# A token scatter with four semaphores, earlier routing, and filler matmuls in one more gap

**Profiler page.** The page is one execution under the profiler, slowest core; times in us unless marked ns, Lnnn a source line. Parts: engine busy times, 40 slices in busy tenths (PEclk is TensorE's granted clock), DMA queues, the critical chain, the costliest instruction groups (busy, mean ns, idle before and its releaser), DMA issues. The chain is left out here.

```text
span 817.0 us, 14797 instructions
## 1 busy us (share of the span) xinstructions
PE 745.0 (91%) x4802; PEld 566.8 (69%) x4803; DVE 406.2 (50%) x807; ACT 331.7 (41%) x885; POOL 218.3 (27%) x216
## 2 busy tenths in 40 slices
PE   7889999999999969999999399999999999999960
PEld 6767676967686747679999367676767677676740
DVE  3767879697888766666954222121222212121214
ACT  1232556366546645563233013434343333434324
POOL 5772212143034003002066402121212212121223
PEclk9997999999999999999999699999999999999985
DMA  9963250505050730051032479522212121221116
GB/s 292 238 149 59 49 140 8 107 2 146 0 106 6 215 72 11 6 206 60 28 104 86 96 241 308 167 31 33 32 32 39 26 39 26 38 31 33 26 15 210
DMA packets 60489, 71.76 MB, mean 88 GB/s; under 512 B 15264, under 2 KB 49952, under 8 KB 59552
## 3 DMA queue, kind: packets, MB, share of 16 engines
q1 hardware_dynamic: 47968, 57.03, 25.9%
q0 software_dynamic: 7152, 9.34, 7.0%
q10 hardware_dynamic: 5328, 4.85, 2.3%
HBM read 45.57 MB, written 25.11 MB: 87 GB/s over the span
## 5 line engine op out<-in xcount | busy, mean ns | idle before, releaser
L1818 PE MATMUL ps<-we,hT 128*128 x624 | 142.8, 382 | 2.5 <-ACT hT L806 2.5
L1818 PEld LDWEIGHTS ps<-we,hT 128*128 128x128 f32 x624 | 119.7, 192 | 35.5 <-issue 20.8
L1798 PE MATMUL ps<-we,xT 128*128 x312 | 140.9, 594 | 0.3 <-issue 0.3
L1321 DVE COPY hp<-ps 128x512 f32<-128x512 f32 x78 | 50.3, 686 | 155.1 <-PE ps L1798 155.1
L1094 DVE TENSOR_REDUCE mx<-ps 128x4 f32<-128x512 f32 (+1 forms) x128 | 103.6, 819 | 21.2 <-PE ps L1616 19.9
L806 ACT ACTIVATE hT<-ps,b1T 128x128 f32<-128x128 f32 x312 | 84.8, 382 | 51.9 <-PE ps L1809 51.8
L1798 PEld LDWEIGHTS ps<-we,xT 128*128 128x128 f32 x312 | 56.2, 190 | 56.6 <-issue 56.5
L604 ACT ACTIVATE xT<-ps 128x256 f32<-128x256 f32 x39 | 14.9, 383 | 172.5 <-PE ps L1781 172.5
L717 ACT ACTIVATE pT<-ps 128x256 f32<-128x256 f32 x128 | 49.2, 384 | 71.1 <-PE ps L1632 60.9
L1616 PE MATMUL ps<-k_stack,q_stack 96*128 96x256 f32 (+1 forms) x256 | 72.4, 368 | 5.5 <-DVE mx L1094 3.0
L583 POOL CAST yidx<-meta 128x1 int32<-128x1 f32 x39 | 7.2, 184 | 235.9 <-ACT yw L815 235.9
(11 more groups left out here) (238 smaller groups left out, 1109.4 us busy)
## 6 DMA issues: line engine op xcount, KB each, us to landing
we<-in_w SPq DMA_DIRECT2D x16, 1024.0 KB, 9.0
k_stack<-k_rows SPq DMA_DIRECT2D x24, 256.0 KB, 4.8
slot_rows<-attn SPq DMA_DIRECT2D x1, 4992.0 KB, 26.2
xs<-slot_rows ACTq DMA_DIRECT2D x37, 128.0 KB, 2.1
k_rows<-k_s SPq DMA_DIRECT2D x16, 256.0 KB, 2.6
q_stack<-q_rows SPq DMA_DIRECT2D x48, 64.0 KB, 5.5
x_raw<-in_xT SPq DMA_DIRECT2D x4, 512.0 KB, 5.3
XW<-in_x SPq DMA_DIRECT2D x4, 512.0 KB, 9.0
```

The costliest lines, as they stand in the source:

```text
L1321: last = nc.vector.tensor_copy(hp[:, c * 512:(c + 1) * 512], ps[:, 2 + c, :])
L1798: m = nc.tensor.matmul(ps[:, 2 + c, :], xT[:, q, k, :], w[:, bass.ds(e, 1), k * HID + c * 512:k * HID + (c + 1) * 512].rearrange("p o n -> ...
L1818: m = nc.tensor.matmul(ps[:, 6, 0:D], hT[:, c, :], w[:, bass.ds(e, 1), KD * HID + c * D:KD * HID + (c + 1) * D].rearrange("p o n -> p (o n)"),
```

**Starting point.**

| what | us |
|---|---|
| median of three runs | 817.57 |
| the profiled execution | 818.71 |
| its span | 817.0 |
| TensorE busy in the span | 745.0 (91%) |
| scatter, first to last of 32 (from 406.92 to 461.56) | 54.6 |
| wait ahead of the copy of the second gates inside it | 1.91 |
| TensorE busy from 390 to 452 / from 452 to 466 / from 550 to 780 | 62.0 of 62 / 0.84 of 14 / 230.0 of 230 |
| granted TensorE clock from 452 to 466 / from 466 to 474 | 0.65 / 0.77 |
| granted TensorE clock from 300 to 310 | 0.66 |
| 48 matmuls of a shared output at full clock / the last ones, after the wait | 5.92 / 7.39 |

**Task.**

```python
x = layernorm(x + attention(x))
x = layernorm(x + block_sparse_attention(x, ctx))
logits = xf @ gate_w + gate_b                  # xf: 2048 rows of 256
top_w, top_i = top_k(logits, 2)
gw = softmax(top_w)
combine = (gw[:, :, None] * one_hot(top_i, 8)).sum(axis=1)
for e in range(8):
    out += combine[:, e:e + 1] * (gelu(xf @ w1[e] + b1[e]) @ w2[e] + b2[e])
shared = gelu(xf @ ws1 + bs1) @ ws2 + bs2
x = layernorm(x + out + shared)
```

**Change tried.** The scatter uses four semaphores in turn, so up to four scatters are in flight, and counts the 32 of them through. The copy of the second gates over the first ones is made in two halves, each as soon as the first-expert rows of that half have landed, two scatters ahead of its use (first half before scatter 14 of the first round, second half before scatter 6 of the second). On VectorE the split of chunk 4 and the output of chunk 1 move from ahead of the routing's second part to behind it. In the glue of the last attention body TensorE gets 14 filler matmuls of 128x512 after `turn_out` and 12 after the turn of `attn`; their results are not used.

```diff
+WARM_T = 14
...
-        xs_in, yw_sent, st_sent = ([sem(f"s_{n}{q}") for q in range(2)]
-                                            for n in ("xs_in", "yw_sent", "st_sent"))
+        xs_in, yw_sent = ([sem(f"s_{n}{q}") for q in range(2)]
+                                            for n in ("xs_in", "yw_sent"))
+        st_sent = [sem(f"s_st_sent{q}") for q in range(4)]
...
-            for q in range(2):
-                sp.wait_ge(st_sent[q], 16 * 2 * T // P // 2)
+            for q in range(4):
+                sp.wait_ge(st_sent[q], 16 * 2 * T // P // 4)
...
-            for k in range(2):
+            HALF_ROWS = T // P // 2
+
+            def second_gates(h):
+                rows = slice(h * HALF_ROWS, (h + 1) * HALF_ROWS)
+                nc.gpsimd.tensor_copy(XW[:, rows, D + 1], r1["g2"][:, rows]).then_inc(s["gate_set"], 1)
+
+            for n in range(2 * T // P):
+                k, t = n // (T // P), n % (T // P)
+                if t == HALF_ROWS - 2 and k:
+                    second_gates(1)
+                if t == 2 * HALF_ROWS - 2 and not k:
+                    second_gates(0)
                 if k:
-                    for q in range(2):
-                        pool.wait_ge(st_sent[q], 8 * T // P)
-                    nc.gpsimd.tensor_copy(XW[:, :, D + 1], r1["g2"][:, :]).then_inc(s["gate_set"], 1)
-                    pool.wait_ge(s["gate_set"], 1)
-                for t in range(T // P):
-                    if t >= 2:
-                        pool.wait_ge(st_sent[t % 2], 8 * k * T // P + 16 * (t // 2))
-                    pool.indirect_dma_start(
-                        out=slot_rows, out_offset=bass.IndirectOffsetOnAxis(ap=slot_tab[:, t, k:k + 1], axis=0),
-                        in_=XW[:, t, :], in_offset=None).then_inc(st_sent[t % 2], 16)
+                    pool.wait_ge(s["gate_set"], 1 + t // HALF_ROWS)
+                if n >= 4:
+                    pool.wait_ge(st_sent[n % 4], 16 * (n // 4))
+                pool.indirect_dma_start(
+                    out=slot_rows, out_offset=bass.IndirectOffsetOnAxis(ap=slot_tab[:, t, k:k + 1], axis=0),
+                    in_=XW[:, t, :], in_offset=None).then_inc(st_sent[n % 4], 16)
...
             h_split(2)
-            x_split(4)
-            y_out(1)
...
             nc.vector.tensor_copy(r1["m2"][:, :], r1["g1"][:, :]).then_inc(s["table_ready"], 1)
+            x_split(4)
+            y_out(1)
...
                 if c is not None:
                     turn_out(c, a)
+                    if n is None:
+                        keep_clock(WARM_T)
...
                     turn(2, lambda r: attn[:, r, :], "at_ps")
+                    if n is None:
+                        keep_clock(WARM // 2)
```

**After the run.** Change in run time: -1.4%.

The kernel takes 806.75 us after the change (median of four runs, 803.77 to 807.08) against 817.45 us before, a ratio of 0.9859 with a 95% interval of 0.9828 to 0.9891. The profiled executions have spans of 805.3 and 817.0 us.

A forecast was written before the change was run, and what follows sets the result against it. TensorE bounds the kernel nearly everywhere, but the scatter sets its handover to the expert tiles. Scatter 6.5, routing 2.6 and fillers 1.5 sum to 10.6 us, perhaps 0.5 us more for clock: 806.5 us, range 803 to 811.

The forecast's parts named there:

- the scatter 6.5: GpSimd's 32 scatters: nearly all of 6.6 us of waits and most of 1.9 us go, less about 1 us; 6.5 us.
- the earlier routing: VectorE's split of chunk 4 and output of chunk 1 move behind the routing, so the scatter starts 2.6 us sooner.
- the filler matmuls: Last glue: 24 matmuls fall from 4.53 to 3.0 us; less 0.5 us of overrun, with a quicker turn, 1.5 us.
- TensorE's clock at the handover: Where TensorE turns to the expert tiles: perhaps 0.5 us of clock gained from the shorter wait there.
- a second copy: Copy of the second gates on GpSimd: making two copies was to cost about 1 us, taken off the scatter's gain.
- the wait at the handover: TensorE's wait of 13.16 us before its first gathered rows for the expert tiles: to shrink by 9.1 to about 4 us.
- The way to be slower that it named: Four scatters choke the queue, each 0.5 us longer on GpSimd, and fillers delay the attention; chance of slower 0.02.
- The 823 us: Kernel time forecast if each of 32 scatters took 0.5 us more and no wait went.
- their saved drain: GpSimd's wait ahead of the copy of the second gates: most of its 1.9 us was to go.
- the overrun of 0.5 us: Last glue: 12 fillers take 2.9 us in a gap of 2.46 us; 0.5 us taken off the fillers' gain.

**Why the prediction was right.**

The forecast was 806.5 us and the measured median 806.75 us, against 817.45 us before. The main cause of the gain is the number of scatters in flight. Before, GpSimd waited for the scatter two back: 15 waits of 10.7 us in all, and 1.9 us more ahead of the copy of the second gates; the 32 scatters took 54.6 us, and TensorE stood still for 13.16 us until their rows could be loaded. With four in flight they take 46.3 us and TensorE waits 3.29 us. Putting back two semaphores alone brought the kernel from 806.75 to 816.29 us; putting four into the kernel before, with nothing else of the change, brought it from 817.88 us (the median of the kernel before on the same chip) to 811.43 us, a ratio of 0.9922 (0.9893 to 0.995). A third pair, with a single copy of the second gates in both, took 814.99 us at a depth of two and 806.34 us at four (0.9963 and 0.9874 of the kernel before). So in three pairs the depth is worth between 6.4 and 9.5 us, of a gain of 10.7 us.

**How close the forecast came is partly luck.** It summed 10.6 us from three terms (the scatter 6.5, the earlier routing 2.6, the filler matmuls 1.5) and added perhaps 0.5 us for TensorE's clock at the handover. In the traces they were 8.30, 2.63 and 1.88 us, less 1.05 us behind the last scatter, with 0.56 us behind the first turn that has another cause than the forecast gave it; these add up to more than the 10.7 us by which the medians differ. The interval of the ratio is some 2.6 us to either side, ten times the miss of 0.25 us. What was right without luck is the path: the scatter holds the handover, its waits go away with more in flight, and the expert stage passes the shift on (342.7 and 343.1 us from the first expert matmul to the end).

**Why four are enough.** In the trace after, a scatter lands 2.4 to 4.7 us after its start, 3.0 us in the median (the longest in any trace with four is 4.8 us); with two in flight again and all else as after, the median is 2.7 us and the longest 4.3 us. At its fastest GpSimd starts one every 1.26 us (0.96 of work and 0.30 between). Two of these periods, 2.52 us, are less than the usual landing, so at a depth of two GpSimd waits nearly every second time, and a late landing stops it at once. Four periods, 5.04 us, are more than the longest landing seen. So the pace goes over from the landing to GpSimd itself: in five traces with four in flight the scatter took 46.3 to 47.0 us, in three with two 52.8 to 58.1 us. Three periods, 3.78 us, lie between the median and the longest; no kernel with three in flight was run. What makes the time at a depth of two vary so much isn't shown. The Trainium skill, "DMA: Bandwidth & Descriptors", section "Anatomy of one DMA — SWDGE (gpsimd) path", puts a fixed cost of about 2.0 us on such a DMA and says that most of it is the confirmation of the write, which fits a wait that more DMAs in flight can hide. The trace's least time from start to landing, 2.4 us, is near that figure, though it counts from GpSimd's instruction, which takes 0.96 us itself.

**The scatter's size was too small in the prediction.** It gave the scatter 6.5 us (nearly all of 6.6 us of waits for the scatter two back and most of 1.9 us ahead of the copy of the second gates, less 1 us for a second copy), and 8.30 us were measured between the two traces. The two half copies took GpSimd 0.43 us, 0.22 us more than the one copy of 0.21 us before, instead of the 1 us added, and the gaps went down to the floor altogether. The 54.6 us before are one trace's; with two in flight others took 52.8 and 58.1 us, so the difference of 1.8 us to the forecast is within what such a scatter varies by. The other way, the prediction let the stretch from the end of the last scatter to TensorE's first turn stand as it was; it was 4.05 us before and 5.10 us in the trace after. The difference lies in the landing of the last scatter: from its end to the issue of the load of `xs` 1.88 us passed before and 2.97 us after. It isn't a fixed price of the depth: of the four other traces with four in flight three have 3.90 to 3.99 us and one 4.63 us for the stretch. The two errors leave 7.25 us where 6.5 us were forecast, and the wait at the handover came to 3.29 us instead of about 4.

**The way to be slower that it named didn't occur.** It was that four in flight make each scatter 0.5 us longer on GpSimd; the 32 took 36.8 us of GpSimd's time against 36.6 us before. The 823 us given for it are also too low for its own condition, that no wait goes: they are the forecast's sum of 10.6 us plus 16 us, and without the scatter's 6.5 us in that sum it would be 829.5 us.

**The half copies were wrongly credited.** The prediction counted their saved drain as part of the gain. With a single copy behind the landing of the whole first round, and four in flight, the kernel took 806.34 us, as good as with the halves within 0.4%, and its scatter 46.59 us against 46.34. With the routing late as well, one copy and halves had the same 46.99 us. GpSimd does stand for 1.79 us and the copy takes 1.09 us, but its 32 scatters took 34.3 us of its time instead of 36.8. What the halves save was lost again to longer instructions, those that meet VectorE's subtractions (below); so the credit belongs to the semaphores.

**Earlier routing** (VectorE splits an activation chunk and writes a shared output behind the routing, not ahead of it) was forecast at 2.6 us and gave 2.63 us up to the first scatter; without it the kernel took 809.26 us, 2.5 us more. It holds because VectorE's delayed split ends at 403.05 us, before TensorE's next turn of a chunk at 403.29 us, and that work of TensorE goes on with no gap.

**The fillers** (unused matmuls that keep TensorE busy in two gaps of the last attention body) were forecast at 1.5 us. In five traces with them, the stretch from the turn of `attn` to that of the routing mask takes 88.55 to 88.60 us, in three without them 90.44 to 90.54 us: 1.9 us. The 24 matmuls behind them ran at the full clock (3.04 us, not 4.53; granted 1.00 from 302 to 306 us, not 0.56), the turn took 1.09 us, not 1.61, and the overrun of 0.5 us that the prediction took off can't be seen in the sum. The measured times alone don't show it: without the fillers the median was 806.79 us, and the interval of its ratio is 0.4% to either side. The fillers don't hold up the work behind them: the first 14 end 0.47 us before the rows of `attn` come, and from the turn of `attn` to the 24 matmuls there are 3.68 us with the 12 fillers between, where the kernel before had 4.06 us.

**The clock at the handover** was a "perhaps 0.5 us". The 48 matmuls behind the first turns took 6.85 us instead of 7.39 (granted clock 0.86 and 0.78), but this isn't bought by the shorter wait: over the eight traces they took 5.99 us after a wait of 2.08 us, 8.27 after 3.04, 6.85 after 3.29, 8.17 after 5.44, 7.46 after 5.46, 7.52 after 8.77, 7.39 after 13.16 and 8.24 after 13.93.

**What to carry to other kernels.**

Compare the time from a DMA's start to its landing with the issuing engine's own period: if the number in flight is at least the longest landing over the period, the issuer sets the pace, and more in flight can't shorten gaps that are already at their least (0.30 us here). Whether fewer would do, by the median landing, wasn't tried here. Before splitting a copy or a drain, ask whether the depth already hides it. For a step worth a quarter of a per cent, compare a stretch between two fixed instructions over several traces; the stretches on TensorE and VectorE repeated here within 0.1 us where whole executions of one kernel differ by 3 to 9 us. Not every stretch repeats so well: the scatter with two in flight took 52.8 to 58.1 us, and there one trace isn't enough.

**What the runs showed of the hardware.**

**A scatter instruction of GpSimd that starts during VectorE's subtraction lasts until 0.8 us after the subtraction's end.** The least time of a scatter is 0.96 us, but in the trace after those that start while VectorE subtracts two operands in SBUF take up to 1.67 us (start, duration, engine, operation):

```profile
426.73 1.23 DVE L861 TENSOR_TENSOR h_s<-h_full,h_s 128x1024 fp32r<-128x1024 f32 x1
...
427.12 1.67 POOL L582 DMA_INDIRECT slot_rows<-XW,slot_tab  x1 [0.30 <-DMA slot_rows<-XW,slot_tab]
...
428.59 1.23 DVE L861 TENSOR_TENSOR h_s<-h_full,h_s 128x1024 fp32r<-128x1024 f32 x1
429.09 1.56 POOL L582 DMA_INDIRECT slot_rows<-XW,slot_tab  x1 [0.30 <-DMA slot_rows<-XW,slot_tab]
...
430.95 0.96 POOL L582 DMA_INDIRECT slot_rows<-XW,slot_tab  x1 [0.30 <-issue]
```

Both end 0.83 us after the subtraction that was running when they started (427.96 and 429.82 us). The eight traces have 256 scatters, at different offsets to VectorE's work. Of the 51 that start with 0.2 us or more of such a subtraction left, 48 end 0.82 to 0.85 us behind it, whatever is left of it, and the other three, each the first scatter of its trace, 1.1 us behind it; none of the 160 scatters that meet no such subtraction takes more than 1.24 us. Scatters that start 0.2 to 0.65 us ahead of one take 1.01 to 1.45 us. One that starts just ahead of it isn't held, as with two in flight and one copy:

```profile
409.50 0.96 POOL L577 DMA_INDIRECT slot_rows<-XW,slot_tab  x1 [1.64 <-DMA slot_rows<-XW,slot_tab]
409.51 1.24 DVE L856 TENSOR_TENSOR h_s<-h_full,h_s 128x1024 fp32r<-128x1024 f32 x1
```

An estimate of what is left in this: 32 scatters of 0.96 us would be 30.7 us, where the trace after has 36.8, so about 6 us of the scatter are such growth, most of it beside the subtractions. With one copy of the second gates and four in flight, GpSimd was draining and copying at this point of the chunk instead, and four of its scatters took 1.5 us or more where the trace after has seven; that is where its 2.5 us come from in the main. The Trainium skill, "SBUF — State Buffer", section "SBUF: two separate sides", says that GpSimd is locked out of the pair of SBUF ports that it shares with VectorE, and can't write its descriptors, while VectorE runs an operation in a perf mode that takes both. The operation here is a subtraction of two operands in SBUF; a wait for its end fits the rows. No run here took VectorE's work away, so the shared ports aren't shown as the reason.

**What the lowered clock costs behind a wait doesn't grow with the wait.** Of the eight traces, the last shared output is slowest but one (8.24 us, granted clock 0.69) after the longest wait of TensorE, 13.93 us, and slowest (8.27 us, also 0.69) after 3.04 us; after 2.08 us it ran at full clock (5.99 us, 1.00), and after 3.29 us it took 6.85 us (0.86). The work is the same 48 matmuls each time. This spread of 2.3 us, and that of the arrival at the last attention body's glue (300.81 to 304.93 us over the eight traces, behind code that is the same in all eight kernels but for 14 fillers that end before it), likely make up part of what one kernel's executions differ by.
